# TensorE's jump over the general path, taken ahead of the adjacency build

## The edit

TensorE's conditional block moves from behind the build to just ahead of it, right after its read of the flag. Where the flag is set, TensorE now first plays its part in the fast build with products of zeros, so that the other engines' counts come out, then makes the general products, and then falls into the fast build's code again: by then VectorE has set the one-hots to zero, so the build adds nothing, while the degrees and sums are formed from the new `adj` by the ordinary code. The general path's own degree and sum products are gone. VectorE, GpSimd and SyncE keep their conditional blocks behind the build. The definitions used by the block move up with it and are left out here, as is the body of `products`, which is unchanged.

```diff
 @block.tensor
                 nc.tensor.matmul(DEG, eye, zeros[:, 0:WJ], start=True, stop=True)
                 read_flag(pe, "pe")
+                with overflowed(pe, "pe"):
+                    for k in range(KT):
+                        pe.wait_ge(s_soh, k + 1)
+                        pe.wait_ge(s_doh, (k + 1) * len(LAYERS))
+                        for j in range(J):
+                            wait(pe, s_bankfree, k * J + j + 1 - len(BUILD))
+                            nc.tensor.matmul(build_bank(k, j)[:, 0:WJ], eye, zeros[:, 0:WJ], start=True, stop=True)\
+                                .then_inc(s_mused, 1)
+                    pe.wait_ge(s_bankfree, KT * J)
+                    pe.sem_inc(s_ohused, 2)
...
+                    with pe.Fori(0, KT) as k:
+                        pe.wait_ge(s_evac, k + 1)
+                        products(k, 0, True, False)
+                        with pe.Fori(1, EG - 1) as c:
+                            products(k, c, False, False)
+                        products(k, EG - 1, False, True)
+                    pe.wait_ge(s_evac, KT + 1)
+                    pe.wait_ge(g_twice, 16)
+                    pe.wait_ge(g_clean, 4)
                 pe.wait_ge(s_hi0, 1)
                 pe.wait_ge(s_lo0, 2)
                 for k in range(KT):
...
 @block.sync, in its conditional block
                     sp.wait_ge(g_twice, 16)
+                    sp.wait_ge(s_mused, (2 * KT - 1) * J)
                     sp.dma_start(x1_all, x_dram[:, :]).then_inc(g_xback, 16)
...
 @block.gpsimd, in its conditional block
-                    pool.memset(one_column_g, 0.0).then_inc(g_ones, 1)
-                    pool.wait_ge(g_ones, 1)
-                    pool.memset(one_column_g[:, P:P + 1], 1.0).then_inc(g_ones, 1)
...
 @block.vector, in its conditional block
                         last.then_inc(s_evac, 1)
+                    dve.wait_ge(s_rel, KT)
+                    dve.wait_ge(s_ohused, 2 + KT * EG)
+                    for one_hots in (*src_oh, *dst_oh):
+                        nc.vector.memset(one_hots, 0.0).then_inc(g_clean, 1)
+                    dve.wait_ge(g_xback, 16)
...
-            @block.tensor
-            def _(pe):
-                with overflowed(pe, "pe"):
-                    pe.sem_inc(s_ohused, 2)
...
-                    pe.wait_ge(s_evac, KT + 1)
-                    pe.wait_ge(g_ones, 2)
-                    nc.tensor.matmul(DEG, one_column_g[:, 0:P], adj[:, 0:WJ], start=True, stop=False)
-                    with pe.Fori(0, KT - 1) as k:
-                        for j in range(J):
-                            nc.tensor.matmul(DEG, one_column_g[:, P - j:2 * P - j], adj[:, ds(k * NP + j * WJ, WJ)],
-                                             start=False, stop=False)
-                    nc.tensor.matmul(DEG, one_column_g[:, 0:P], adj[:, 0:WJ], start=False, stop=True)
-                    for c in range(AHEAD):
-                        for k in range(KT - 1):
-                            sum_ahead(k, c)
-                    pe.wait_ge(g_twice, 16)
-                    pe.wait_ge(g_xback, 16)
```

More of the change, by code:

```diff
@@ L374, in sum_ahead, with edge_rows, overflowed @@
                                  stop=(k == KT - 2 and h == 1))
+        EG = 400
+        assert E <= P * EG
+        onehot_dst = rdeg[:, 0:NP].bitcast(F16)
+        iota_dst = parts[:, 0:NP]
+        src_f, dst_f = state[:, 0:EG], state[:, EG:2 * EG]
+        src_g, dst_g = state[:, 2 * EG:3 * EG].bitcast(I32), state[:, 3 * EG:4 * EG].bitcast(I32)
+        onehot_src = state[:, 4 * EG:4 * EG + P].bitcast(F16)
+        iota_g = state[:, 4 * EG + P:4 * EG + P + P // 2].bitcast(F16)
+        def edge_rows(dram, tile):
+            full = E // EG
+            yield dram[0:full * EG].rearrange("(p c) -> p c", c=EG), tile[0:full, :]
+            if E > full * EG:
+                yield dram[full * EG:E].rearrange("(o c) -> o c", o=1), tile[full:full + 1, 0:E - full * EG]
+        g_fill, g_edges, g_iota, g_edge_f = sem("g_fill"), sem("g_edges"), sem("g_iota"), sem("g_edge_f")
+        s_oh, s_ohused, s_evac, s_rel = sem("s_oh"), sem("s_ohused"), sem("s_evac"), sem("s_rel")
+        g_twice, g_clean = sem("g_twice"), sem("g_clean")
+        N_GEDGES = 2 * len(list(edge_rows(src, src_g)))
+        def overflowed(eng, name):
+            return eng.If(FLAG[name] > 0)
         with nc.Block() as block:
@@ L755, in _, with products @@
                 read_flag(pe, "pe")
+                with overflowed(pe, "pe"):
[8 more added lines that the diff above has]
+                    pe.sem_inc(s_ohused, 2)
+                    def products(k, c, start, stop):
+                        n = k * EG + c
+                        pe.wait_ge(s_oh, n + 1)
+                        for i in range(J):
+                            last = nc.tensor.matmul(ps[i][:, 0:WJ], onehot_src[:, ds((n % 2) * P, P)],
+                                                    onehot_dst[:, ds((n % 2) * NP + WJ * i, WJ)], start=start, stop=stop)
+                        last.then_inc(s_ohused, 1)
+                        return last
+                    with pe.Fori(0, KT) as k:
[7 more added lines that the diff above has]
+                    pe.wait_ge(g_clean, 4)
                 pe.wait_ge(s_hi0, 1)
@@ L774, in _ @@
                                 sum_ahead(k - 1, c)
[L777 to L801, removed]
             @block.sync
```

## The program it belongs to

```python
h = relu(layernorm(x));  x = x + segment_sum(h[src], dst) @ W0.T + b0
h = tanh(relu(layernorm(x)) @ W_in + b_in)
deg = clip(segment_sum(ones, dst), 1)
for _ in range(12):
    agg  = segment_sum(h[src], dst) / deg
    diff = tanh(gelu(agg @ W1 + b1) @ W2 + b2)
    h    = h + (diff - relu(clearance) * h) * 0.5
return x + h
```

## The kernel as it stood

| | before |
|---|---|
| median of 3 runs | 1247.58 us (1246.98 to 1247.74) |
| the profiled execution's own time | 1247.46 us |
| span of its profile | 1245.2 us |
| TensorE busy | 1195.3 us (96%), 8512 matmuls |
| VectorE busy | 828.2 us (67%) |
| ScalarE busy | 311.1 us (25%) |
| mean granted TensorE clock | 0.976 |
| chain that ended last, by engine | PE 84%, DVE 13%, issue 2%, ACT 1% |

### Its profile

One profiled execution on the slowest core, in us unless ns is written; L12 is line 12 of the kernel. 1 busy time (PEld: TensorE's weight loads), 2 busy tenths in 40 slices (PEclk: granted clock), 3 DMA queues, 4 the chain that ended last, 5 costly groups with the idle time before them and its releaser, 6 DMA issues.

```text
span 1245.2 us, 20166 instructions
## 1 busy us (share of the span) xinstructions
PE 1195.3 (96%) x8512; PEld 702.7 (56%) x8512; DVE 828.2 (67%) x1502; ACT 311.1 (25%) x616; POOL 58.4 (5%) x48
## 2 busy tenths in 40 slices
PE   3679999999999999999999999999999999999997
PEld 2556665655555555555555555555555555555555
DVE  8999997856656566566565655665656656566556
ACT  5567773421111111111111211111111111111112
POOL 9530000000000000000000000000000000000000
PEclk8669998999999999999999999999999999999999
DMA  4000002010000000000000000000000000000100
GB/s 137 2 2 2 1 2 69 31 67 1 1 1 1 1 1 1 1 1 1 1 1 1 2 1 1 1 1 1 1 1 1 2 1 1 1 1 1 53 24 29
DMA packets 10510, 13.89 MB, mean 11 GB/s; under 512 B 1226, under 2 KB 9074, under 8 KB 10036
## 3 DMA queue, kind: packets, MB, share of 16 engines
q1 hardware_dynamic: 7024, 10.94, 2.5%
q10 hardware_dynamic: 3396, 1.65, 0.5%
HBM read 7.70 MB, written 4.89 MB: 10 GB/s over the span
## 4 chain that ended last, share of the span: by engine, by line
PE 84%; DVE 13%; issue 2%; ACT 1%; DMA 0%; SPq 0%; DVEq 0%
PE psum L998 57%; PE psum L1069 8%; PE psum L1079 7%; PE psum L764 4%; PE psum L372 3%; PE psum L366 3%; DVE adj L598 2%; DVE work L1345 1%; DVE adj L574 1%; DVE work L1339 1%; DVE work L1373 1%; DVE work L1326 1%; DVE agg L1320 1%; DVE work L1352 1%; DVE state L1375 1%
## 5 line engine op out<-in xcount | busy, mean ns | idle before, releaser
L998 PE MATMUL psum<-adj,parts 128*128 128x384 f16 (+5 forms) x4312 | 835.0, 350 | 0.0
L998 PEld LDWEIGHTS psum<-adj,parts 128*128 128x128 f16 x4312 | 417.4, 98 | 363.8 <-issue 0.7
L1188 ACT ACTIVATE work<-work 128x512 f32<-128x512 f32 (+2 forms) x85 | 49.2, 579 | 581.6 <-DVE work L1352 581.6
L1320 DVE TENSOR_TENSOR agg<-psum,rdeg 128x512 f32<-128x512 f32 (+3 forms) x85 | 52.4, 617 | 207.7 <-PE psum L998 206.4
L1183 ACT ACTIVATE work<-psum,b_col,gelu_scale 128x512 f32<-128x512 f32 (+3 forms) x170 | 112.5, 711 | 233.7 <-PE psum L1069 233.7
L1079 PEld LDWEIGHTS psum<-w_half,work 128*128 128x128 f16 x1800 | 106.5, 98 | 23.9 <-issue 11.7
L1345 DVE SCALAR_TENSOR_TENSOR work<-work,mlp_scale 128x512 f16<-128x512 f32 (+3 forms) x170 | 115.0, 677 | 5.2
L1079 PE MATMUL psum<-w_half,work 128*128 128x128 f16 x1800 | 114.9, 220 | 3.4 <-DVE work L1345 2.7
L1069 PE MATMUL psum<-work,w_half 128*128 128x512 f16 (+3 forms) x510 | 109.2, 350 | 1.9 <-DVE work L1326 1.1
L1339 DVE TENSOR_SCALAR work<-work,mlp_scale 128x512 f16<-128x512 f32 (+3 forms) x170 | 75.5, 444 | 40.3 <-PE psum L1079 38.9
L534 ACT ACTIVATE adj<-psum 128x448 f16<-128x448 f32 x175 | 91.9, 544 | 36.7 <-PE psum L764 36.5
(11 more groups left out here) (180 smaller groups left out, 657.1 us busy)
## 6 DMA issues: line engine op xcount, KB each, us to landing
x_scratch<-parts SPq DMA_DIRECT2D x1, 1600.0 KB, 5.2
parts<-x_scratch SPq DMA_DIRECT2D x1, 1600.0 KB, 6.5
rdeg<-rdeg_scratch SPq DMA_DIRECT2D x1, 1568.0 KB, 7.1
x_scratch<-parts SPq DMA_DIRECT2D x4, 256.0 KB, 2.2
parts<-x_scratch SPq DMA_DIRECT2D x1, 896.0 KB, 8.3
parts<-in_x ACTq DMA_DIRECT2D x3, 256.0 KB
parts<-in_x ACTq DMA_DIRECT2D x4, 192.0 KB
out<-parts SPq DMA_DIRECT2D x3, 256.0 KB
```

The lines of the kernel that those rows point to most:

```text
L998: last = nc.tensor.matmul(bank[:, 0:n_columns], parts[:, at:at + D], adj[:, k * NP + K0[c] * P:k * NP + K0[c] * P + n_columns], start=(k = ...
```

## Measured

About level: a run takes 0.48% less time than it did.

| | before | after |
|---|---|---|
| median | 1247.58 us (1246.98 to 1249.82, 5 runs) | 1242.22 us (1240.05 to 1242.67, 5 runs) |
| ratio | | 0.9952, 95% interval 0.9939 to 0.9965 |
| span of the profile | 1245.2 us | 1240.2 us |

Against the forecast 1243.9 us (3.7 us saved) the saving is half again as large.

The account below looks back on a forecast made before the run. TensorE was taken to bound the kernel, with 84% of the chain of waits. 1247.6 - 4.5 (gain behind the build) + 0.8 (late start in front) = 1243.9 us, 8 times in 10 between 1242.0 and 1246.6.

Parts of the forecast that it names:

- passes to the end: From the adjacency build's end onward TensorE hardly stops, so time saved there shortens the whole kernel; TensorE is 84% of the chain.
- the gain behind the build: Behind the adjacency build, removing TensorE's jump lets the first feature product begin 4.4 to 4.7 us earlier; counted as 4.5 us.
- short stop of one to two us: Ahead of the first feature product, TensorE would still idle one to two us, waiting for VectorE's first scaled sum.
- The price in front: Ahead of the build, the added jump starts TensorE 0.5 to 2.0 us late; part is made up, 0.8 us charged.
- The start of the build: First build product, at 76.77 before, would start at 77.3 to 78.8, after the jump's 2.73 us and the flag's read.
- VectorE paces TensorE there: In the build, VectorE sets TensorE's pace until about 79.4 and again at the second tile, making up part of the delay.
- the stop: Behind the build's last product, TensorE stands 2.73 us at the jump, waiting only for its own instruction stream.
- The other side: Stop left at build's end drops the clock, late start delays its rise 2 us: 1248.0 us; no chance of its own.

## Review

### Why the prediction was right in its direction and too small in its size

- **The main cause.** TensorE's jump over the general path used to stand at the end of the adjacency build, where its engine ran without pause at the full clock. There it cost 6.0 us, not the 2.73 us that the profile shows as idle: the gap ahead of the next product was 2.89 us longer than without the jump, and the granted clock behind it fell to 0.50 (1.2 GHz), which made the work up to the next long run of products take 10.00 us in place of 6.89, 3.11 more. Ahead of the build the same jump adds 2.83 us of idle time, but the build's end comes only 0.98 us later, as TensorE has VectorE's one-hots to wait for there in any case. 6.0 - 1.0 is the 5.0 us by which the span shrank. Two waits for ScalarE, put into the changed kernel behind the build with no branch in them, show the two parts of the price: with one of 2.30 us the kernel took 1247.35 us, and in the profiled execution the clock fell to 0.50 again; with one of 0.99 us the clock stayed at 1.00 and the kernel took 1242.63 us.

- **That time saved from the end of the build onward "passes to the end"** was right. The long run of sum products began 5.02 us earlier, and the span is 5.0 us shorter.

- **The step that failed: the gain behind the build, set at 4.5 us, measured 6.0.** The mechanism was right, the term was mis-sized, in two places. First, the prediction let the first feature product begin near 206.7 to 207.0, which has VectorE ready 2.2 to 2.5 us after its last work; it took this from the 2.56 us that VectorE stood idle before. But those 2.56 us were a wait for TensorE's late first product: without it VectorE is ready 1.17 us after its last work. So the "short stop of one to two us" that was expected ahead of the feature product never came. That product began at 206.79 although the build ended 0.98 us later, so the gain up to there is 5.54 us (4.56 + 0.98). Second, the prediction stopped counting at that product, which still ran at the low clock before (1.58 us for the 8 against 1.12); this is worth another 0.46 us (6.00 - 5.54).

- **The price in front, set at 0.8 us, measured 0.98 in one pair of executions.** That the two are so close is in part luck. The start of the build was forecast at 77.3 to 78.8 and came at 79.62. The forecast counted the jump from 74.6, but the product that starts at 74.51 ends only at 75.06 (74.51 + 0.55), and the read and the jump begin behind it. Against that, 1.88 of the 2.85 us were made up, more than the prediction had counted on. That VectorE paces TensorE there, the reason given, is borne out by the first tile, which took 3.83 us in place of 4.91 at the same clock. With TensorE's jump left out altogether the build began 2.25 us after the product ahead of it, as it did before the change, and the kernel took 1240.67 us (ratio 0.9939 to before, against 0.9952 with the jump in front; the intervals overlap).

- **What the stop is.** The prediction called it the instruction stream's, and did not ask why it took 2.73 us. With the jump left at its old place but over a body of a single wait, the next product started 0.32 us after the last one, as without a branch, the work up to the long run of products took 7.20 us in place of 13.21, and the kernel took 1241.34 us. So the cost hangs on how far the jump goes. That it is the fetch of the far code agrees with the transfers: the kernel before shows one instruction packet of 0.02 MB as the stop begins, the changed kernel one ahead of the build, and there is none at these places where the jump is short or left out. Moving the jump and shortening its distance gave the same time within their intervals (ratios 0.9952 and 0.9947).

- **The other side** that the prediction named (a stop left at the build's end still drops the clock, and the late start puts off the clock's rise by 2 us, so that nothing is won) did not come true: no stop was left, and the rise came some 0.7 us later (about 83.4 us against 82.7). Its first half is real all the same, as the wait of 2.30 us shows, with which the kernel took 1247.35 us.

### What to carry to other kernels

Price a stop of TensorE by where it stands: behind a stretch at full clock a stop of 2.30 or 2.73 us cost in the profiled executions 2.2 to 2.5 times its idle time (5.65 and 6.0 us), and one of 0.99 us little more than itself (1.10 us); in front of work that another engine paces, a delay of 2.85 us cost a third of it. A rarely taken path can cost even when it is jumped over; put the jump where the engine waits anyway, or keep the skipped body short (here a body of one wait left no visible stop). And an idle time that a profile puts down to another engine is an upper bound of one's own delay, not its size: take the shortest delay that the rows allow as a case as well.

### What was not expected of the hardware

The clock's rise at the start of the build comes at different times with the same code. Windows of before and, behind them, of the kernel whose jump behind the build goes over a body of one wait; its first build product also starts at 76.77:

```profile
82.00:82.50 0.50, 0.50 (x6) 0.30 (x7) 0.50 (x2) 0.28 (x1) 0.00 (x0) 0.50 0.00 0
82.50:83.00 0.50, 0.50 (x7) 0.34 (x7) 0.50 (x2) 0.25 (x1) 0.00 (x0) 0.77 0.00 0
```

```profile
84.50:85.00 0.50, 0.50 (x5) 0.28 (x3) 0.50 (x1) 0.00 (x0) 0.00 (x0) 0.50 0.00 0
85.00:86.00 1.00, 1.00 (x9) 0.67 (x8) 1.00 (x1) 0.45 (x1) 0.00 (x0) 0.64 0.00 0
```

The clock rose some 3 us later there (about 85.7 us against 82.7, from the mean clock of the windows), and the build's last sums started 1.18 us later (203.73 against 202.55). That is as much as the price read for the jump in front, so the 0.98 us, from one pair of executions, is not safely the jump's alone. It may also be one reason why single executions of one kernel spread over some us (before: 1244.83 to 1250.73); that is not shown. The kernel with the wait of 2.30 us fell into two groups, seven executions at 1247.24 to 1248.21 us and three at 1244.68 to 1244.80; the distance of about 3 us is that of the low clock behind the stop, so in those three the clock may have stayed up. Only one execution, of the first group, was profiled, so this is not shown.

The jump of TensorE over the long path seems to take longer in front of the build than the 2.73 us behind it: with it, the build's first product came 5.10 us after the product ahead of it, and 2.26 us without. But the flag's read stands between. The product ahead ends at 75.08 (74.52 + 0.56), the instruction packet moves at 76.5, and the first product starts at 79.62, 3.1 us behind the packet; in the two kernels with the added waits it is 2.7 and 2.8 us. Behind the build, in the kernel before, the packet moves at 203.2, 2.6 us ahead of the product at 205.76. So the jump takes nearly the same time at both places, and some 1.4 us in front pass ahead of its packet, the flag's read among them.
